# Two PSUM banks for the K scaling, and another order of heads in P times V

### Which function is being tuned?

```python
# x: (4, 4096, 1024); 16 query heads of 64, 4 key/value heads
xn = layernorm(x)
q = rmsnorm((xn @ wq.T).reshape(B, L, 16, 64), q_norm_w)
k = rmsnorm((xn @ wk.T).reshape(B, L, 4, 64), k_norm_w)
v = (xn @ wv.T).reshape(B, L, 4, 64)
# query head h uses key/value head h % 4
attn = softmax(q @ k.T / 8 + slope[h] * (j - i), masked to i - 16 <= j <= i)
att = (attn @ v).reshape(B, L, 1024) @ wo.T
xp = xn shifted by one token
r = sigmoid((mu_r * xn + (1 - mu_r) * xp) @ W_r.T)
kf = square(relu((mu_k * xn + (1 - mu_k) * xp) @ W_k.T))
return x + att + r * (kf @ W_v.T)
```

### What was edited?

The four pieces of K scaling use banks A and B in turn instead of bank A alone, each with its own gate. In P times V the loop runs over the slots `s` of the transposed P in the order of memory instead of over the heads `h`, so that the eight even heads come first and the eight odd heads after them. The products themselves, their operands and their places are the same.

```diff
--- before.py
+++ after.py
@@ -620,10 +620,14 @@
                     psS_free = (s_v.h, s_v.n)
             Q_APPLIED_V = s_v.n
             T.wait_ge(s_s.h, KR_S)
+            kb_i = 0
             for ci in range(2):
                 for (c0, c1) in [(0, 512), (512, TT)]:
-                    mm_gate("A")
-                    last = T.matmul(psA[0:128, 0:c1 - c0],
+                    bank = "A" if kb_i % 2 == 0 else "B"
+                    kb_i += 1
+                    ps = psA if bank == "A" else psB
+                    mm_gate(bank)
+                    last = T.matmul(ps[0:128, 0:c1 - c0],
                                     selkT[0:NKV, 128 * ci: 128 * ci + 128],
                                     krow[0:NKV, c0:c1], start=True, stop=True)
                     s_t.inc(last)
@@ -631,8 +635,8 @@
                     s_v.inc(V.scalar_tensor_tensor(
                         kbuf[:, TT * ci + c0: TT * ci + c1],
                         kbuf[:, TT * ci + c0: TT * ci + c1], knw[:, 0:1],
-                        psA[0:128, 0:c1 - c0], op0=ALU.mult, op1=ALU.mult))
-                    bank_free["A"] = (s_v.h, s_v.n)
+                        ps[0:128, 0:c1 - c0], op0=ALU.mult, op1=ALU.mult))
+                    bank_free[bank] = (s_v.h, s_v.n)
             K_APPLIED_V = s_v.n
             emit_r_filler(1, "A")
 
@@ -713,8 +717,8 @@
                     T.wait_ge(s_s.h, pv_evac_v)
                 else:
                     T.wait_ge(psPV_free[0], psPV_free[1])
-                for h in range(NH):
-                    s = (h % 2) * 8 + h // 2
+                for s in range(NH):
+                    h = 2 * (s % 8) + s // 8
                     kv = h % 4
                     lhs = vbuf[0:kw, 256 * ss + 64 * kv: 256 * ss + 64 * kv + 64]
                     rhs = ptbuf[0:kw, qlen * s: qlen * s + qlen]
```

### Where does the old version spend its time?

The page is one execution under the profiler, slowest core; times in us unless marked ns, Lnnn a source line. Parts: engine busy times, 40 slices in busy tenths (PEclk is TensorE's granted clock), DMA queues, the critical chain, the costliest instruction groups (busy, mean ns, idle before and its releaser), DMA issues.

```text
span 2000.3 us, 17394 instructions; the slowest of 8 cores (1984.1 to 2000.3 us)
## 1 busy us (share of the span) xinstructions
PE 1738.7 (87%) x7264; PEld 1037.6 (52%) x7264; DVE 499.0 (25%) x610; ACT 188.2 (9%) x260; POOL 53.2 (3%) x36
## 2 busy tenths in 40 slices
PE   2798688999979868899979986899997996889998
PEld 0453488744344357864425436884442533887443
DVE  0343323001134433200124243310104423330010
ACT  0001111000000111100000012100000002110000
POOL 0000000000200000000110000000011000000001
PEclk9798678699989868889989977879998996887999
DMA  7021000332212100042241110004123120002211
GB/s 217 0 85 42 1 1 1 103 109 84 75 52 84 42 1 1 1 128 84 84 126 43 44 41 1 1 1 149 63 84 126 42 84 0 1 1 73 96 42 42
DMA packets 59844, 112.81 MB, mean 56 GB/s; under 512 B 1860, under 2 KB 10312, under 8 KB 59544
## 3 DMA queue, kind: packets, MB, share of 16 engines
q1 hardware_dynamic: 59768, 111.70, 17.6%
HBM read 103.31 MB, written 8.39 MB: 56 GB/s over the span
## 4 chain that ended last, share of the span: by engine, by line
PE 82%; DVE 7%; ACT 4%; issue 3%; DMA 2%; DVEq 1%; SPq 1%; POOL 0%; ACTq 0%; POOLq 0%
PE psA L176 29%; PE psS L176 28%; PE psB L176 25%; DVE pbuf L176 3%; DVE lrow L176 1%; DVE xnbuf L176 1%; ACT ptbuf L176 1%; DMA xbuf<-xin 1%; DVEq L176 1%; ACT asub L176 1%; ACT L176 1%; SPq L176 1%; DVE lbuf L176 1%; PE psPV L176 0%; DMA wslot<-w_wr 0%
## 5 line engine op out<-in xcount | busy, mean ns | idle before, releaser
L176 PE MATMUL psA<-asub,wslot 128*128 128x112 f32 (+1 forms) x1280 | 204.6, 328 | 57.1 <-ACT asub L176 57.1
L176 PE MATMUL psS<-xmix,wslot 128*128 128x512 f32 x512 | 228.7, 606 | 0.0
L176 PEld LDWEIGHTS psA<-asub,wslot 128*128 128x128 f32 x1280 | 195.2, 241 | 60.6 <-issue 60.6
L176 PE MATMUL psB<-asub,wslot 128*128 128x112 f32 (+1 forms) x1280 | 203.7, 328 | 0.0
L176 PEld LDWEIGHTS psB<-asub,wslot 128*128 128x128 f32 x1280 | 198.2, 244 | 0.0
L176 PEld LDWEIGHTS psS<-xmix,wslot 128*128 128x128 f32 x512 | 99.8, 196 | 124.1 <-issue 124.1
L176 PE MATMUL psA<-xnbuf,wslot 128*128 128x512 f32 x256 | 125.7, 640 | 12.5 <-DVE xnbuf L176 9.8
L176 PE MATMUL psA<-xmix,wslot 128*128 128x512 f32 x256 | 122.2, 634 | 10.1 <-ACT xmix L176 7.8
L176 PE MATMUL psB<-xmix,wslot 128*128 128x512 f32 x256 | 113.3, 596 | 0.7 <-DMA wslot<-w_wr 0.7
L176 PE MATMUL psS<-xnbuf,wslot 128*128 128x512 f32 x256 | 111.2, 593 | 0.0
L176 PE MATMUL psS<-scr,wslot 128*128 128x512 f32 x256 | 111.2, 593 | 0.0
(11 more groups left out here) (95 smaller groups left out, 1372.6 us busy)
## 6 DMA issues: line engine op xcount, KB each, us to landing
wslot<-w_wq SPq DMA_DIRECT2D x8, 2048.0 KB, 15.5
wslot<-w_wo SPq DMA_DIRECT2D x8, 2048.0 KB, 9.3
wslot<-w_wr SPq DMA_DIRECT2D x8, 2048.0 KB, 10.0
wslot<-w_wkf SPq DMA_DIRECT2D x8, 2048.0 KB, 13.2
wslot<-w_wvf SPq DMA_DIRECT2D x8, 2048.0 KB, 12.9
xbuf<-xin SPq DMA_DIRECT2D x4, 2112.0 KB, 19.7
yout<-xnbuf SPq DMA_DIRECT2D x4, 2048.0 KB, 10.3
wslot<-w_wk SPq DMA_DIRECT2D x4, 1024.0 KB, 14.0
```

The lines of the kernel that those rows point to most:

```text
L176: inst = getattr(eng, attr)(*a, **kw)
```

### How long did it take before?

| What | Value |
|---|---|
| time, median of 2 runs | 2023.17 us (2003.45 to 2042.88) |
| profiled execution, its own time | 2001.85 us |
| profiled execution, span of the slowest core | 2000.3 us |
| spans of the eight cores | 1984.1 to 2000.3 us |
| granted TensorE clock of the slowest core, mean | 0.88 of full speed |
| TensorE matmul busy | 1738.7 us (87%) |
| VectorE busy | 499.0 us (25%) |
| ScalarE busy | 188.2 us (9%) |
| share of TensorE in the chain that ended last | 82% |

### Faster or slower?

Faster: a run takes 1.7% less time than it did.

The kernel became faster, by a ratio of 0.983 with a 95% interval of 0.978 to 0.988 (1968.5 against 2002.8 us, the averages of the executions that enter it); whether the gain is over 2% stays open. The medians of all executions are 1967.06 us (11 runs, the fastest 1965.36) and 2019.67 us (10 runs, the fastest 1990.63). Those ended at 1987.5 us before and at 1962.5 us after: 25.0 us, 1.26%.

A forecast was written before the change was run, and what follows sets the result against it. TensorE was taken to bound both changed stages, by waits and its clock rather than work. From the profiled 2001.9 us, -10 (K scaling) + 6 (last subtile) - 7 (clock) gave about 1991 us, between 1974 and 2012.

The forecast's parts named there:

- K scaling on two banks: K scaling: 16-column products no longer gate their successors, so the filler starts earlier; about 2.6 us a tile, 10 us in four.
- Unpaired products in P times V: P times V: eight heads of one half in a row form no pairs; about 3.6 us instead of 1.75, 1.8 more.
- Hidden in four of five subtiles: P times V: the longer product ends near 765.4, before its copy begins near 766.5 behind ScalarE's Exp, so costs nothing there.
- The last subtile: Last subtile: its copy waits for the product itself, so the longer product costs 1 to 2 us a tile, 4 to 8 in all.
- The clock: Output projection's first group: shorter idle time may keep the clock; at most 1.78 us sixteen times, 28 us; a quarter counted, 7.
- The starting point: Whole kernel: the forecast's terms were summed from the profiled 2001.9 us.

### Why was the prediction right in kind and too small?

The direction was right and the mechanisms that the prediction named were seen; two of their sizes were off, and one sum came out by luck. The time, 1967 us, lies 24 us below the forecast of 1991 and 7 us below the range's lower end of 1974; as a share, 0.5% less was forecast and 1.7% measured (1.26% on the undisturbed cores, those that ran at the higher granted clock). The main cause of the gain is that TensorE's clock stays up in the output projection that follows P times V: the first four projections of each tile fell from 269.4 to 245.6 us in four tiles, 23.8 of about 25 us, and the time at half clock from the end of P times V through them fell from 94.0 to 22.0 us. The 8.8 us of the K scaling and the 7.3 us lost in the last subtile nearly cancel.

**K scaling on two banks, forecast 10 us saved: right.** The stage fell from 32.6 to 23.8 us, 2.2 us a tile instead of 2.6. With this part alone the undisturbed cores ended 12.1 us earlier than before; most of the rest came from the QK product of the second subtile, which then ran at full clock in three of four tiles.

**Unpaired products in P times V: right, a little oversized.** The prediction said that the new order puts eight products on one half of the output partitions behind each other, so that they no longer run in pairs, and gave them 3.6 us, about twice the 1.75 us in pairs. They took 2.95. The estimate came from full-array products, whose weights have 128 columns; here they have 64, which may be the reason, but no run tested it. The Trainium skill, page "TensorEngine Tiling (Array Packing)", Key Properties, says that different tiles of the array can load weights and multiply in parallel; the trace agrees, since 56 records in alternating order (16 products and 12 of them once more) took 2.90 us, and 32 records in the order by halves 2.95.

**Hidden in four of five subtiles: right.** From the start of P times V to that of the projection 84.8 us became 84.9, because the copy in between waits on ScalarE for the Exp in front of it. With P times V and its copy issued ahead of three quarters of that Exp, the idle time of TensorE fell from 56.1 to 37.2 us.

**The last subtile, forecast 4 to 8 us lost: right in the sum, and in part by luck.** It grew by 7.3 us. The prediction put the whole loss on the longer P times V, 1 to 2 us a tile, but that made 2.9 us in all, 0.7 us a tile; the other 4.4 us are in the projection behind it, which the prediction did not name. With the order of heads left as before and the idle time filled, that projection still grew by 2.1 us, so not all of the 4.4 us is due to the order in the last subtile itself; where the rest comes from was not tested.

**The clock: the step that failed in size.** The prediction bounded the gain of a shorter idle time at 28 us, by the first group of each projection alone, and counted a quarter of it, 7 us. Measured were 23.8 us net, and 28.0 without the 4.2 us of new waits for VectorE inside the projections. The first group was too small a bound, since the second was slow as well (3.16 us against 1.95), and a quarter was a guess where the profile of before had a hint: after 2.46 us of idling, in the fourth subtile, the first two groups took 2.71 and 2.92 us, less than the 3.73 and 3.16 after 3.91 us.

```profile
770.99 3.16 PE L176 MATMUL psB<-asub,wslot 128*128 128x112 f32 x16
...
820.18 2.71 PE L176 MATMUL psA<-asub,wslot 128*128 128x112 f32 x16 [2.46 <-ACT asub L176]
822.69 2.92 PE L176 MATMUL psB<-asub,wslot 128*128 128x112 f32 x16
```

The reason given was half of it. The longer product acts twice: it shortens the idle time and it lengthens the work ahead of it. With the order of heads as before and twelve products computed twice in the first four subtiles, the projections took 245.1 us, as after; so the order as such is not what keeps the clock. With the new order but ScalarE's copy made late, so that TensorE idled 4.14 us, longer than before the change, they took 250.0 us; so the shorter idle time is not needed for most of the gain. With the old order and the copy made early, so that only the idle time was shorter, the time at half clock between P times V and the projection's end, in 16 subtiles, fell from 96.0 to 35.8 us; so the longer work is not needed for most of it either. The whole change left 22.0. The two lengths don't settle it alone: with the old order and the copy made late, subtiles with the same work (3.69 us) and the same idle time (5.34 us) were at half clock for 3.4 us in 16 cases and 6.8 us in 15. What else decides, the moment of the idle time perhaps, stays open.

The Trainium skill, page "TensorE: Matmul & The Clock Gate", section "What's actually happening", says that "the default state is throttled, and activity releases the throttle". The trace agrees for these stretches: the granted clock is 0.50 in the first group after 3.91 us of idling, and back at 1.00 two groups later. It doesn't agree for the projection of the last subtile, which stayed at 0.50 through 23.8 us without a gap.

**The starting point.** The forecast subtracted from 2001.9 us, the profiled execution, whose slowest cores lagged the other six by about 10 us at a lower clock (2000.3 against at most 1990.7 us). From 1990.7 and with the measured terms the same sum, -8.8 + 7.3 - 23.8 and -0.6 for all the rest, gives 1965 us. Of the 34 us by which the two averages behind the measured ratio differ, 25 are thus the change on undisturbed cores; the other 9 come from lagging cores, and no run shows whether the change has a part in that.

### What carries over to other kernels?

A gap in which TensorE waits for another engine may be worth filling: here the work behind it ran faster when the gap was filled with slower or repeated products, and these cost nothing as long as they ended before the copy could start. Whether that holds for another gap has to be measured there. A chain of waits that is made shorter should be checked for the wait behind it: with P times V and its copy moved ahead of most of the Exp, the kernel gained in clock and idle time and gave back 21.6 us to VectorE's order of work. And a change that costs in one place only (here the last subtile, 7.3 us) can be left out there: with the repeated products in the first four subtiles alone, the last one grew by 2.1 us and the kernel ended 4.9 us earlier than after.

### What was not expected of the hardware?

The projection of the last subtile, with 64 columns instead of 112, ran for 23.8 us without a gap and stayed at a granted clock of 0.50, before and after alike: 16 records took 3.62 us, longer than the 1.95 us that 16 records of 112 columns take at full clock. Busy records alone did not bring the clock back there.

```profile
842.63 3.62 PE L176 MATMUL psB<-asub,wslot 128*128 128x64 f32 x16
```

A longer idle time did not always cost more: in the old order, idle times of mostly 3.91 us left the clock at half for about as long (96.0 us in 16 subtiles) as idle times of mostly 5.35 us did (90.8).
